# A block that ends without GpSimd's closing drain, in a fused attention and mixture-of-experts kernel

### What does this kernel compute?

```python
x = x + tanh(g_xattn) * attention(ctx, ctx, layernorm(x), mask, W_merge, b_merge)
# the expert layer, on h = layernorm(x)
router_probs = softmax(h @ Wr)
expert_idx = argmax(router_probs)
outs = [gelu(h @ W1[e] + b1[e]) @ W2[e] + b2[e] for e in range(8)]
x = x + tanh(g_ffn) * max(router_probs) * outs[expert_idx]
```

### What was edited?

```diff
-        block = stack.enter_context(nc.Block())
+        block = stack.enter_context(nc.Block(no_gpsimd_drain=True))
```

### What does the profiler show before the change?

One profiled execution on the slowest core, in us unless ns is written; L12 is line 12 of the kernel. 1 busy time (PEld: TensorE's weight loads), 2 busy tenths in 40 slices (PEclk: granted clock), 3 DMA queues, 4 the chain that ended last, 5 costly groups with the idle time before them and its releaser, 6 DMA issues.

```text
span 165.6 us, 4530 instructions
## 1 busy us (share of the span) xinstructions
PE 133.0 (80%) x1082; PEld 120.6 (73%) x1082; DVE 112.2 (68%) x524; ACT 111.5 (67%) x382; POOL 94.9 (57%) x128
## 2 busy tenths in 40 slices
PE   0487699898898894139699999999999999999500
PEld 0255488797897873013599999999999999999400
DVE  1668956987897988855377489299397595895200
ACT  3745558989988643200698898888888888987200
POOL 8788883177667677772006628547357277276510
PEclk9999999999999999656999999999999999999975
DMA  4899999961111111211323313213123132011000
GB/s 128 244 381 422 419 448 425 386 174 54 39 66 33 54 50 52 68 50 35 81 60 87 88 40 93 67 50 93 41 71 92 40 81 76 16 32 50 9 0 0
DMA packets 11998, 19.44 MB, mean 117 GB/s; under 512 B 2225, under 2 KB 8884, under 8 KB 11344
## 3 DMA queue, kind: packets, MB, share of 16 engines
q1 hardware_dynamic: 9680, 14.92, 26.4%
q0 software_dynamic: 2304, 4.37, 8.0%
HBM read 14.36 MB, written 5.37 MB: 119 GB/s over the span
## 4 chain that ended last, share of the span: by engine, by line
PE 58%; issue 8%; DVE 8%; DMA 8%; POOL 5%; ACT 5%; SPq 3%; POOLq 0%; ACTq 0%; DVEq 0%
PE bank L1035 21%; PE bank L1024 21%; PE bank L924 6%; DMA xs<-in_x 5%; POOL table L389 4%; PE bank L909 3%; PE bank L1014 3%; DVE st L628 3%; ACT ms L471 2%; SPq L282 2%; PE bank L898 2%; DMA table<-rows,slot 1%; DMA hx<-table 1%; PE bank L882 1%; POOL out L422 1%
## 5 line engine op out<-in xcount | busy, mean ns | idle before, releaser
L422 POOL DMA_INDIRECT out<-ob,oidx x39 | 41.1, 1053 | 41.0 <-DVE ob L848 29.9
L544 ACT ACTIVATE act<-bank,w1s 128x128 f32<-128x128 f32 x156 | 44.5, 369 | 9.5 <-PE bank L1024 8.2
L1035 PE MATMUL bank<-w2s,act 128*128 128x128 f32 x312 | 41.4, 276 | 0.6 <-ACT act L544 0.6
L389 POOL DMA_INDIRECT table<-rows,slot x32 | 31.7, 990 | 17.6 <-issue 14.3
L1024 PE MATMUL bank<-htt,w1s 128*128 128x128 f32 x312 | 41.2, 275 | 0.0
L1035 PEld LDWEIGHTS bank<-w2s,act 128*128 128x128 f32 x312 | 38.0, 192 | 0.9 <-ACT act L544 0.9
L1024 PEld LDWEIGHTS bank<-htt,w1s 128*128 128x128 f32 x312 | 37.9, 192 | 0.0
L528 ACT ACTIVATE hln<-hx 128x128 f32<-128x128 f32 x39 | 19.8, 507 | 12.2 <-DMA hx<-table 12.1
L833 DVE COPY w1s<-w 128x516 f32 x39 | 18.1, 463 | 5.8 <-issue 3.0
L821 DVE COPY gp<-hx 128x2 f32<-128x2 f32 x39 | 6.3, 162 | 17.0 <-issue 15.3
L837 DVE COPY w2s<-w 128x512 f32 x39 | 16.2, 416 | 0.0
(11 more groups left out here) (116 smaller groups left out, 206.1 us busy)
## 6 DMA issues: line engine op xcount, KB each, us to landing
hx<-table SPq DMA_DIRECT2D x39, 67.0 KB, 1.8
w<-in_w SPq DMA_DIRECT2D x1, 2064.0 KB, 17.7
w<-in_w SPq DMA_DIRECT2D x1, 2048.0 KB, 21.9
xs<-in_x SPq DMA_DIRECT2D x1, 1024.0 KB, 8.1
ct<-in_ctx_t SPq DMA_DIRECT2D x1, 1024.0 KB, 11.4
cn<-in_ctx_n SPq DMA_DIRECT2D x1, 1024.0 KB, 13.4
out<-ob,oidx POOLq DMA_INDIRECT x39, 2.3
table<-zrow SPq DMA_DIRECT2D x1, 536.0 KB, 25.2
```

The costliest lines, as they stand in the source:

```text
L389: nc.gpsimd.indirect_dma_start(out=table, out_offset=bass.IndirectOffsetOnAxis(ap=slot[:, b:b + 1].bitcast(U32), axis=0), in_=rows[:, b, : ...
L422: nc.gpsimd.indirect_dma_start(out=out, out_offset=bass.IndirectOffsetOnAxis(ap=oidx[u][:, 0:1].bitcast(U32), axis=0), in_=ob[u][:, :], in ...
L544: last = nc.scalar.activation(act[u][:, cs], up_ps[u][:, cs], ACT.Gelu, bias=w1s[u][:, F + c:F + c + 1])
L1035: last = nc.tensor.matmul(dn_ps[u][:, 0:D], act[u][:, cs], w2s[s % STEP][:, cs], start=(c == 0), stop=(c == FC - 1))
```

### How long did it take before?

| what | value |
|---|---|
| time, median of 3 runs | 167.68 us (167.49 to 168.21) |
| profiled execution, its own time | 167.39 us |
| profiled execution, its span | 165.6 us |
| TensorE busy | 133.0 us (80%) |
| VectorE busy | 112.2 us (68%) |
| ScalarE busy | 111.5 us (67%) |
| GpSimd busy | 94.9 us (57%) |
| indirect stores to `out` | 39, busy 41.1 us in total |

### What happened to the run time?

The edit saved 3.5% of the run time.

The changed kernel takes 161.81 us, the median of 4 runs (161.37 to 162.29), against 167.80 us for the kernel before in its 4 runs. The ratio is 0.9645, with a 95% interval of 0.9616 to 0.9674: 6.0 us less.

A forecast was written before the change was run, and what follows sets the result against it. The prediction took the end to be bound by a tail of some 6.3 us with no engine busy, not by arithmetic. Taking 3.1 us for the drain, 167.68 - 3.1 = 164.6 us, range 162.0 to 167.6 us.

The forecast's parts named there:

- The last landing at about 159.3 us and 6.3 us of tail behind it: At the program's end: GpSimd's last indirect store lands at about 159.3 us, and the span runs on to 165.6 us.
- All of that tail on the path that sets the end: After the last landing: block closing, drains, meeting of the engines and program closing, some 6.3 us, all set the end.
- The bodies of the engines untouched, so nothing moves ahead of the tail: Ahead of the tail: the change takes out one tail instruction only; stores still have to land, so the 159.3 us stay.
- What the drain costs has no row of its own: At the block's closing: the profile was said to give no row for the drain, so its cost was bounded otherwise.
- The closing meeting at about the 0.8 us of the opening, so that up to 5.5 us are the drain: In the tail: the meeting costs about the opening's under 0.8 us, leaving up to 5.5 us for drain or other closing work.
- A little over half of 5.5 us, 3.1 us, as the drain: In the tail: the drain was estimated at 3.1 us of the up to 5.5 us, giving 164.6 us.
- The way to no change: At the closing: drain finds nothing outstanding, or a later step does the same work; about 167.6 us, within 0.5% chance 0.20.
- The way to a slower end: At the closing: the replacing meeting passes engine to engine, 0.8 us more, drain free; 168.5 us, chance of slower 0.04.

### Why was the prediction right in its direction and wrong in its size?

The cause of the measured outcome: GpSimd's closing drain took 5956 ns, started only after all stores had landed, and everything behind it waited. Without it the kernel went from 167.80 to 161.81 us; with the same drain put back by hand, and the new form of meeting kept, it took 167.88 us and the drain 5953 ns. Drains after 33, 39 and 72 indirect DMAs took 2763, 3245 and 5956 ns, and one with none behind the drain before it 46 ns: about 82 ns for each indirect DMA that GpSimd had issued since its last drain, although all of them had landed.

- **The last landing at about 159.3 us and 6.3 us of tail behind it: right.** The drain began at 159.4 us, and the span ended at 165.6 us.
- **All of that tail on the path that sets the end: right.** The other engines had finished their own drains by 156.3 us and waited for GpSimd.
- **The bodies of the engines untouched, so nothing moves ahead of the tail: right.** From the start of the last store to the end it went from 8.5 to 2.6 us, and nothing else gave time.
- **"What the drain costs has no row of its own": wrong.** It had one. The views of busy time leave such instructions out, and the chain that ended last stopped at the last store; but the view of the instructions of line 66, where the block closes, lists them, and there stood 5956 ns. The forecast was an estimate of something that could have been read.
- **The closing meeting at about the 0.8 us of the opening, so that up to 5.5 us are the drain: mis-sized.** The meeting took 0.2 to 0.3 us. The opening's 0.8 us hold more than a meeting: in the trace of the kernel before, the constants were written from 0.3 us on and GpSimd's drain of 172 ns started at 0.4 us, and its first semaphore instruction only came at 0.6 us.
- **A little over half of 5.5 us, 3.1 us, as the drain: the step that failed.** Nothing in the profile spoke for a half. The drain was 5.96 of the 6.3 us, so 161.8 us came out where 164.6 were forecast, and this lies below the range, which began at 162.0. Even the upper bound of 5.5 us was too low, by the 0.5 us that the meeting was priced too high.
- **The way to no change, a drain that finds nothing outstanding and so costs nothing, or a later step that does the same work: refuted.** Every landing had been seen before the drain, and it still took 5.96 us; with it gone the time fell by 6.0 us, so nothing behind it, within the measured time, took the work over. With GpSimd's waits taken out of the kernel before and the drain kept, it took 166.63 us instead of 167.65: the drain's work ran beside the last landing and was not shortened by it.
- **The way to a slower end, a meeting by semaphores that costs 0.8 us more: refuted.** With the drain put back and that meeting kept, the kernel took 167.88 us against 167.65, and the span ended 0.2 to 0.3 us behind the drain, as in the kernel before.

What stays open is what the drain does for each DMA. It does not go by bytes or rows moved: the drain behind 39 stores of together 2.10 MB took longer (3245 ns) than the one behind 33 DMAs of which 32 moved 2.20 MB (2763 ns). But all 72 indirect DMAs of this kernel have 32 packets and 128 row indices each, so the runs do not tell whether the 82 ns go by instruction, by packet or by index.

### What carries over to other kernels?

A stretch at the end without any busy time is not empty: ask for the instructions of the line that closes the block, where drains and semaphore instructions have rows with durations, before you estimate. In this kernel every indirect DMA is waited for by semaphore, the 32 table stores by SyncE and the others by GpSimd, so the closing drain had no landing left to wait for, and it cost 82 ns for each of the 72. In another kernel whose GpSimd issues many indirect DMAs, look first whether every one of them is waited for in this way; where one is not, taking the drain out is a risk that these runs do not measure. Whether the drain's work for each DMA is needed by anything that runs later is not shown here. Where a drain has to stay, one placed earlier, in a gap of GpSimd, takes its share out of the end: here 2.8 us of it went into an idle stretch of 10.7 us.

### What did the runs show of the hardware?

In these runs GpSimd's drain took time in proportion to the indirect DMAs, of 128 row indices each, issued since the last drain, even when every one had landed: 46 ns for none, 2763 for 33, 3245 for 39, 5956 for 72. That work ran beside the landing of the last store where no wait held the drain back: it was over 6.0 us after the last store's instruction, with the landing inside. A drain's row started when its sequencer reached it and also held the rest of the older work: 1591 ns with constants still being written, 7023 instead of 5956 ns with the last store's instruction still under way.
